# A decoder layer on one core: half-chunk decays in the scan, ACT's scaling one step ahead, and a reordered last MLP norm and start

## The diff under test

- The decay product works on half chunks. A new constant matrix `pair_con` picks, by four small products, rows in which the high and the low part of a token's log decay stand on neighbouring partitions; one product per half then sums both parts. Per step there are three 128 x 512 products in place of four, and POOL's `affine_select` writes 1,024 columns in place of 2,048. The pairs are formed once, ahead of the scan, by PE and ACT.
- dt*x of the next step is made by ACT in eight small scalings, after the square of the gated row, and no longer by DVE; it has two buffers. The copy of C and B for a step is made one step earlier.
- DVE's two passes on the state (decay, add) become eight small fused instructions, one per head.
- In front of the attention, POOL waits for the last MLP norm before it takes the second keys remainder; the queries of the last block are transposed and split earlier.
- At the start, two of the four first tiles are squared by DVE, the first block of x is normalised before the weights are split, and ACT splits the second pair of weight columns after the input. PE runs spare products (`keep_warm`): 7 and 2 at the start, 5 ahead of the scan.

```diff
+        at = [0]
+        a_upper = carve(parts, at, 2, SSM_HEADS, HALF)
+        a_pairs = carve(parts, at, TILES, 2, SSM_HEADS)
...
# POOL
-                nc.gpsimd.tensor_copy(a_step, log_parts[:, tile]).then_inc(a_copied, 1)
+                nc.gpsimd.tensor_copy(a_step, a_pairs[:, tile].bitcast(f32)).then_inc(a_copied, 1)
...
             keys_remainder(0)
             out_rstd(mlp, BLOCKS - 1)
+            pool.wait_ge(mlp.normed, TILES)
             keys_remainder(1)
...
# ACT
+            def weigh_input(n, b, tile):
+
+                act_e.wait_ge(xdt_ready, n)
+                need(act_e, intra_filled, n - 1)
+                need(act_e, xw_ready, n - 1)
+                for h in range(SSM_HEADS):
+                    weighed = nc.scalar.mul(xdt[b][:, h, :], xtok[:, tile, h * HEAD_DIM:(h + 1) * HEAD_DIM],
+                                            dt[:, tile, h:h + 1])
+                weighed.then_inc(xdt_ready, 1)
...
-                    need(act_e, gain_filled, n - 1)
-                    nc.scalar.copy(cb_step[:, b], cb[:, tile]).then_inc(cb_copied, 1)
...
+                    def weigh_following():
+                        if not (isinstance(n, int) and n == TILES - 1):
+                            weigh_input(n + 1, 1 - b, following[1])
+                            need(act_e, gain_filled, n)
+                            nc.scalar.copy(cb_step[:, 1 - b], cb[:, following[1]]).then_inc(cb_copied, 1)
...
# DVE
-                        dve.wait_ge(xw_ready, n)
-                    nc.vector.tensor_tensor(xdt, xtok[:, tile, :].rearrange("p (h e) -> p h e", h=SSM_HEADS),
-                                            per_head(dt[:, tile, :], HEAD_DIM), ALU.mult).then_inc(xdt_ready, 1)
...
-                        dve.wait_ge(state_decayed, n)
-                        nc.vector.tensor_tensor(state[:, 1 - b], bank(5).rearrange("p (h e) -> p h e", e=HEAD_DIM),
-                                                state[:, 1 - b], ALU.add).then_inc(state_ready, 1)
-                    need(dve, state_ready, n - 1)
-                    nc.vector.tensor_tensor(state[:, b], state[:, b], per_head(edges[:, 1, tile, :], HEAD_DIM), ALU.mult) \
-                        .then_inc(state_decayed, 1)
+                        for h in range(SSM_HEADS):
+                            update = nc.vector.scalar_tensor_tensor(state[:, 1 - b, h, :], state[:, 1 - b, h, :],
+                                                                    edges[:, 1, last[1], h:h + 1],
+                                                                    bank(5)[:, h * HEAD_DIM:(h + 1) * HEAD_DIM],
+                                                                    ALU.mult, ALU.add)
+                        update.then_inc(state_ready, 1)
...
-            add_bias_low(1), add_bias_low(2)
+            add_bias_low(1)
+            query_low(BLOCKS - 1)
+            add_bias_low(2)
...
+            norm_first_x()
             dve.wait_ge(vec_loaded, 16)
             dve.wait_ge(win_conv_loaded, 16)
             split_win_low(range(KD))
-            norm_first_x()
...
# PE
+            def keep_warm(k, count):
+
+                spare = v_sb[0].rearrange("p h e -> p (h e)")
+                for _ in range(count):
+                    nc.tensor.matmul(bank(k, DIM), spare[:, 0:P], spare[:, 0:DIM], start=True, stop=True)
+
+            pe.wait_ge(memory_set, 2)
+            keep_warm(7, 7)
             transpose_input(0)
+            keep_warm(7, 2)
...
+            pe.wait_ge(z_drained, TILES)
+            keep_warm(0, 5)
             pe.wait_ge(log_decay_ready, 1)
...
+            for half in range(2):
+                at, width = half * TILES * SSM_HEADS, TILES * SSM_HEADS
+                last = product(bank(3)[:, at:at + width], [(pick[:, half, part, :], log_parts[:, :, part, :])
+                                                           for part in range(2)])
+            last.then_inc(pairs_filled, 1)
...
-                    for h in range(2):
-                        heads = slice(h * SSM_HEADS // 2, (h + 1) * SSM_HEADS // 2)
-                        last = product(bank(h), [(later_high, a_upper[:, part, heads, :]) for part in range(2)])
-                    last.then_inc(decay_filled, 1)
+                    whole = a_step[:, 0, :].unsqueeze(2).broadcast_to([P, SSM_HEADS, HALF])
+                    product(bank(0), [(later_half[:, 0, :], a_upper[:, 0])])
+                    product(bank(1), [(later_half[:, 0, :], whole), (later_half[:, 1, :], a_upper[:, 1])]) \
+                        .then_inc(decay_filled, 1)
...
-            queries(1), queries(2)
+            queries(1)
+            pe.wait_ge(mlp.summed, TILES)
+            transpose_query(BLOCKS - 1)
+            queries(2)
...
                 if n == 0:
-                    pe.wait_ge(mlp.summed, TILES)
-                    transpose_query(BLOCKS - 1)
-                if n == 1:
                     queries(BLOCKS - 1)
```

More of the change, by code:

```diff
@@ L97 @@
 CON_COLS = _at
+PAIR = {}
+_at = 0
+for _name, _n in [("pick", 2 * 2 * P), ("later_half", 2 * P)]:
+    PAIR[_name] = slice(_at, _at + _n)
+    _at += _n
+PAIR_COLS = _at
+HALF = P // 2
 def steps(engine, first, count, peeled=1, last=0):
@@ L186, in decoder_program @@
         mlp_gu_low = sb("mlp_gu_low", KD, (2 * MLP_FULL + 1) * P, dtype=f32r)
-        later_high = sb("later_high", P, dtype=f32r)
         keys = [sb(f"keys{b}", GROUPS, GROUP_HEADS, CTX, life=split_stage) for b in range(BATCH)]
@@ L221, in decoder_program @@
         gatedT_high = sb("gatedT_high", INNER // P, P, dtype=f32r, life=scan)
-        gatedT_low = sb("gatedT_low", INNER // P, P, dtype=f32r, life=scan)
         scan.close()
-        work = sb("work", 2 * CONV_TILES * BLOCK + 2 * SSM_HEADS + (3 + 1) * TILES * SSM_HEADS, life=early)
+        work = sb("work", 2 * CONV_TILES * BLOCK + (3 + 1) * TILES * SSM_HEADS, life=early)
         parts = sb("parts", 2 * KD * BLOCK, dtype=f32r, life=early)
+        later_half = sb("later_half", 2, P, dtype=f32r, life=early)
+        a_step = sb("a_step", 2, SSM_HEADS, dtype=f32r, life=early)
         at = [0]
@@ L242, in decoder_program @@
         decay = carve(work, at, SSM_HEADS, P)
-        xdt = carve(work, at, SSM_HEADS, HEAD_DIM)
+        xdt = [carve(work, at, SSM_HEADS, HEAD_DIM), carve(work, [INNER], SSM_HEADS, HEAD_DIM)]
         xd = carve(work, at, SSM_HEADS, HEAD_DIM)
@@ L252, in decoder_program @@
         at = [2 * CONV_TILES * BLOCK]
-        a_step = carve(work, at, 2, SSM_HEADS)
         edges = carve(work, at, 3, TILES, SSM_HEADS)
@@ L265, in decoder_program @@
         at = [0]
-        a_upper = carve(parts, at, 2, SSM_HEADS, P)
+        a_upper = carve(parts, at, 2, SSM_HEADS, HALF)
+        a_pairs = carve(parts, at, TILES, 2, SSM_HEADS)
+        gatedT_low = carve(parts, at, INNER // P, P)
         log_parts = hs[:, 0, 0:2 * TILES * SSM_HEADS].rearrange("p (t a h) -> p t a h", a=2, h=SSM_HEADS)
+        pair_con = hs[:, 1:BLOCK_TILES, :].rearrange("p t d -> p (t d)")
+        pick = pair_con[:, PAIR["pick"]].rearrange("p (u a n) -> p u a n", u=2, a=2)
+        later_pair = pair_con[:, PAIR["later_half"]].rearrange("p (u n) -> p u n", u=2)
+        assert PAIR_COLS <= (BLOCK_TILES - 1) * DIM
         early.close()
@@ L312, in bank @@
             return psum[:, 512 * k:512 * k + n]
-        decay_psum = psum[:, 0:SSM_HEADS * P].rearrange("p (h t) -> p h t", t=P)
+        decay_psum = psum[:, 0:SSM_HEADS * P].rearrange("p (u h t) -> p u h t", u=2, t=HALF)
+        pairs_filled, pairs_ready = sem("pairs_filled"), sem("pairs_ready")
         con_loaded, vec_loaded, kv_loaded = sem("con_loaded"), sem("vec_loaded"), sem("kv_loaded")
@@ L326, in decoder_program @@
         win_high_ready, win_low_ready = sem("win_high_ready"), sem("win_low_ready")
-        later_ready, hT_split = sem("later_ready"), sem("hT_split")
+        hT_split = sem("hT_split")
         wout_folded = sem("wout_folded")
@@ L346, in decoder_program @@
         y_decayed, y_skipped, y_summed = sem("y_decayed"), sem("y_skipped"), sem("y_summed")
-        state_decayed, state_ready = sem("state_decayed"), sem("state_ready")
+        state_ready = sem("state_ready")
         gated_ready, gated_squared = sem("gated_ready"), sem("gated_squared")
@@ L503, in _ @@
                         .then_inc(v_rows_loaded, 16)
+            sp.wait_ge(hT_filled, KD * BLOCKS)
+            sp.dma_start(pair_con, d["pair_con"]).then_inc(con_loaded, 16)
             sp.wait_ge(conv_filled, CONV_TILES * BLOCKS)
@@ L651, in spread_decay, with weigh_state @@
                 need(pool, decay_filled, n)
-                nc.gpsimd.tensor_copy(a_step, log_parts[:, tile]).then_inc(a_copied, 1)
+                nc.gpsimd.tensor_copy(a_step, a_pairs[:, tile].bitcast(f32)).then_inc(a_copied, 1)
                 wait_alone(pool, a_copied, n + 1)
-                nc.gpsimd.affine_select(out=a_upper.rearrange("p a h t -> p (a h) t"),
```

(97 more changed lines are left out.)

## The computation

```python
# mixer: rmsnorm, in_proj, causal conv + silu, then for each token, 8 heads of 64, state 128
def step(h, inputs):
    dA_t, dt_t, B_t, x_t, C_t = inputs          # dA = exp(dt * A)
    dBx = jnp.einsum('bh,bn,bhp->bhpn', dt_t, B_t, x_t)
    h = h * dA_t[:, :, None, None] + dBx
    y = jnp.einsum('bhpn,bn->bhp', h, C_t)
    return (h, y)
y = y + D[None, None, :, None] * x
y = rmsnorm(y * jax.nn.silu(z), ssm_norm_w) @ out_proj_w.T
# layer
x = _layernorm(x + mixer_and_mlp(x))
x = _layernorm(x + cross_attention(x, ctx_1024))   # 16 heads, 77 context rows
x = _layernorm(x + int8_ffn(x))
```

## Where the time went without the edit

| what | before |
|---|---|
| time, median of 3 | 577.4 us |
| the profiled execution | 574.48 us |
| its span | 572.8 us |
| PE busy | 510.1 us (89%) |
| DVE busy | 391.4 us (68%) |
| ACT busy | 271.5 us (47%) |
| POOL busy | 239.3 us (42%) |
| chain that ended last | PE 70%, DVE 13%, ACT 5%, POOL 5%, issue 4% |
| 0 to 14 us: PE busy | 2.09 us |
| 95 to 113 us: PE busy, granted clock | 12.85 us, 0.72 |
| 127 to 222 us (scan): PE, DVE, POOL, ACT busy | 90.74, 87.57, 83.49, 40.16 us |
| 337 to 358 us: PE, DVE busy, granted clock | 11.05, 19.05 us, 0.78 |

### Its profile

The page is one execution under the profiler, slowest core; times in us unless marked ns, Lnnn a source line. Parts: engine busy times, 40 slices in busy tenths (PEclk is TensorE's granted clock), DMA queues, the critical chain, the costliest instruction groups (busy, mean ns, idle before and its releaser), DMA issues.

```text
span 572.8 us, 8960 instructions
## 1 busy us (share of the span) xinstructions
PE 510.1 (89%) x3140; PEld 434.4 (76%) x3140; DVE 391.4 (68%) x672; ACT 271.5 (47%) x533; POOL 239.3 (42%) x233
## 2 busy tenths in 40 slices
PE   1988899599999996899999993799999989999994
PEld 1877788466777775689889882699899868888884
DVE  2738865677999999756854778777897454646333
ACT  5786467634444446653431662556655342314140
POOL 1442022899998885434341452000520033334151
PEclk9998999699999998899999996899999999999998
DMA  8100320200000003300000000000000000101011
GB/s 313 41 2 2 35 34 2 101 1 1 0 0 0 0 0 106 151 0 1 2 1 1 1 0 1 0 2 2 1 2 1 1 0 2 38 1 38 1 37 37
DMA packets 12172, 13.70 MB, mean 24 GB/s; under 512 B 5482, under 2 KB 10346, under 8 KB 11882
## 3 DMA queue, kind: packets, MB, share of 16 engines
q1 hardware_dynamic: 12138, 13.25, 7.4%
HBM read 10.35 MB, written 2.26 MB: 22 GB/s over the span
## 4 chain that ended last, share of the span: by engine, by line
PE 70%; DVE 13%; ACT 5%; POOL 5%; issue 4%; DMA 1%; DVEq 0%; POOLq 0%; SPq 0%; ACTq 0%
PE psum L1513 50%; PE psum L1833 6%; PE psum L1708 4%; PE psum L1820 3%; DVE stream L1325 2%; DVE q_pairs L1395 2%; DVE work L1238 2%; PE psum L1554 1%; DMA wide<-in_win 1%; POOL work L670 1%; PE psum L1722 1%; ACT psum L925 1%; PE psum L1596 1%; POOL act_low L724 1%; DVE hT_low L1129 1%
## 5 line engine op out<-in xcount | busy, mean ns | idle before, releaser
L724 POOL TENSOR_TENSOR act_low<-late,act_high 128x512 fp32r<-128x512 f32 x44 | 57.0, 1295 | 71.0 <-ACT act_high L970 71.0
L962 ACT ACTIVATE late<-psum 128x512 f32<-128x512 f32 (+1 forms) x48 | 28.6, 597 | 81.4 <-PE psum L1513 81.2
L1339 DVE TENSOR_TENSOR late<-late,psum 128x512 f32<-128x512 f32 x44 | 30.0, 685 | 42.5 <-PE psum L1513 39.8
L1154 DVE SCALAR_TENSOR_TENSOR work<-psum,vec,work 128x509 f32<-128x509 f32 (+2 forms) x72 | 48.3, 739 | 0.0
L538 POOL TENSOR_SCALAR block_in_rstd<-cross_mean_var 128x4 f32<-128x4 f32 x4 | 0.8, 194 | 107.0 <-DVE cross_mean_var L1454 106.8
L970 ACT CAST act_high<-late 128x512 fp32r<-128x512 f32 (+1 forms) x48 | 29.5, 615 | 31.3 <-PE psum L1513 23.8
L1046 ACT ACTIVATE prob<-prob 128x616 f32<-128x616 f32 x32 | 23.0, 718 | 42.0 <-DVE prob L1420 42.0
L1708 PEld LDWEIGHTS psum<-work 128*128 128x128 f32 x256 | 29.8, 191 | 14.7 <-DVE work L1238 12.8
L1310 DVE TENSOR_TENSOR late<-psum,stream 128x256 f32<-128x256 f32 x32 | 13.4, 423 | 40.0 <-PE psum L1513 33.3
L1833 PEld LDWEIGHTS psum<-values,probT 128*128 128x128 f32 (+1 forms) x320 | 36.9, 191 | 3.6 <-ACT probT L1039 3.5
L1513 PE MATMUL psum<-work 128*128 128x512 f32 (+2 forms) x86 | 37.0, 532 | 2.9 <-ACT work L923 2.1
(11 more groups left out here) (218 smaller groups left out, 1594.4 us busy)
## 6 DMA issues: line engine op xcount, KB each, us to landing
stream<-in_x SPq DMA_DIRECT2D x4, 512.0 KB, 7.8
out<-late SPq DMA_DIRECT2D x4, 512.0 KB, 2.9
ffn_gu<-in_ffn_gu SPq DMA_DIRECT2D x1, 1536.0 KB, 8.5
mlp_gu<-in_mlp_gu SPq DMA_DIRECT2D x1, 1408.0 KB, 5.9
wide<-in_win SPq DMA_DIRECT2D x1, 768.0 KB, 5.7
mlp_down<-in_mlp_down SPq DMA_DIRECT2D x1, 768.0 KB, 4.2
ffn_down<-in_ffn_down SPq DMA_DIRECT2D x1, 768.0 KB, 9.8
keys<-keys SPq DMA_DIRECT2D x4, 154.0 KB
```

Source lines behind the costliest of these rows:

```text
L724: nc.gpsimd.tensor_tensor(act_low[:, m, :], act[:, m % 2, :], act_high[:, m, :].bitcast(f32), ALU.subtract).then_inc(p.act_ready, 1)
L962: nc.scalar.activation(silu_gate[0:rows, m % 2, :], bank(2 + 2 * (m % 2))[0:rows], ACT.Silu) \
L1154: nc.vector.scalar_tensor_tensor(conv[:, m + u, shift:], psum[:, at + 512 * u:at + 512 * u + BLOCK - shift], conv_w[:, conv_place[m + u], ...
L1339: nc.vector.tensor_tensor(act[:, m % 2, :], silu_gate[:, m % 2, :], bank(3 + 2 * (m % 2)), ALU.mult) \
```

## Timing with the edit

Faster: a run takes 2.9% less time than it did.

The changed kernel takes 560.5 us (median of 4 runs, 558.1 to 562.9), the kernel before 576.7 us (4 runs, 575.7 to 579.3). The ratio is 0.9711, with a 95% interval of 0.9676 to 0.9746: it is 16 us faster.

The account below looks back on a forecast made before the run. The prediction held that the change acts where PE is not simply full. Norm and queries 7, scan 4.5, start 2 and entry 1.5 us sum to 15 us, giving 562 us, range 555 to 569 us.

Parts of the forecast that it names:

- The norm: Last MLP norm: with POOL held back, DVE's four tiles fall from 7.37 us to about 1.2 us, saving about 6 us.
- The sign: Last MLP norm: DVE's four tiles ended just as POOL's run of remainder and dequantisation ended.
- the query parts, which read PSUM: In front of the attention: POOL running beside the low parts of the queries was expected to cost little.
- The earlier last queries: In front of the attention: splitting the last queries earlier, while DVE would wait for PE and ACT, adds 1 us.
- The scan: Scan steps of 6.88 us: each gets 0.3 us shorter, over 15 steps 4.5 us.
- the product: Scan step: one decay product of four falls out of the chain, about 0.25 us.
- the earlier copy of C and B: Scan step: takes a small wait from PE, bringing the product's 0.25 us to 0.3 us a step.
- POOL's and DVE's relief: Scan: lies off the chain of decay product, exponential, mask, head products and projection; DVE's mask starts right after the exponential.
- The start: Kernel start: the norm of x, at 9.56 us behind the weights' split, can begin about 2 us earlier; 2 us carried through.
- The entry to the scan: Before the scan: warm clock and halved select save about 2 us, pairs' way gives about 0.5 us back: 1.5 us.

## Review

### Why the prediction was right, and where it was not

The main cause of the 16 us is POOL's run in front of the attention. In the kernel before, DVE's four passes of the last MLP norm stood still while POOL wrote a keys remainder and dequantised FFN weights: 7.37 us, where the passes take 1.38 us with POOL held back. With that one wait added to the kernel before, and nothing else, the way from the norm to the first score maximum shrank by 5.98 us, and the time fell by about 8 us (ratio 0.986, 0.979 to 0.994). With the wait alone taken out of the changed kernel the norm took 7.29 us again. The next largest causes are one PE product less in every step of the scan (3.6 us) and the earlier last queries (2.9 us).

- **The norm, 6 us predicted.** Right, in mechanism and size: 5.98 us. The sign was that the passes ended as POOL's run ended. The forecast that the query parts, which read PSUM, would not suffer beside POOL held too: four take 3.10 us either way.
- **The earlier last queries, 1 us predicted.** Too small. With the old order put back, the way into the attention grew by 2.89 us. The prediction did not add up the waits that DVE has in the old order, 1.40 us for ACT's high parts and 1.36 us for ACT's biased queries, 2.76 us.
- **The scan, 0.3 us a step and 4.5 us in all predicted.** The number is nearly right, 5.1 us measured, but only part of its reasons. Right is the product: with a fourth decay product put back, the scan took 3.6 us longer, 0.25 us a step. Wrong is that the earlier copy of C and B takes a wait from PE in every step: from the eighth exponential to the sixteenth a step with four products took 6.88 us with the early copy and 6.87 us in the kernel before, with the late one. Wrong too is that POOL's and DVE's relief lies off the chain. In the kernel before that held from the sixth step on. In the second to the fifth step DVE had waited 1.25 to 1.27 us for POOL, its mask began 1.85, 1.46, 1.36 and 1.40 us after the exponential had begun in place of about 1.17 us, and these steps took 7.50, 7.16, 7.06 and 7.09 us. The remaining 1.5 us were gained there; in another execution with the scan of before, where the fourth and fifth step took only 6.89 and 6.88 us, it would have been 1.1 us. The prediction had read a single step of the later kind. With dt*x put back on DVE, the mask of the changed kernel came no later, so it is not that; POOL's select, which fell from 2.28 to 1.15 us a step in the traces, is the likely cause, but it was not put back alone.
- **The start, 2 us predicted.** Within what the executions show, but the profile after has 1.2 us. The first product waits for the first block of x and for the weights. When the weights landed at about 8 us, it began at 10.9 to 11.2 us in three other executions of forms of the changed kernel, 2.7 to 3.0 us ahead of the 13.85 us of before; in the profile after they landed at 9.75 us and it began at 12.66 us. The prediction took the moved norm as the gain, 9.56 to about 7.5 us, and did not see that the landing is then next in line. It gave the spare products no price at the start. With the weights landed at about 7.8 us in both, an execution with them began its first exponential at 106.91 us and one without them at 110.15 us (PE's first product alone, at 10.88 and 11.62 us, shows only a small part of this).
- **The entry to the scan, 1.5 us predicted.** Wrong. The stretch from the ready log decays to the first exponential was 5.10 us and is 5.04 us. PE does stay at the full clock (granted clock 0.50, the lower of its two levels, before from 105 to 113 us, and 1.00, the upper one, after from 102 to 110 us; values between are means of both), and the decay products end 3.8 us earlier in the span. But ACT has an exponential of the edges with its table load, token copies, and the copy of C and B to do first, and those set the first exponential, 0.8 us after PE's last decay product. In the kernel before this queue ended at 112.34 us and PE's products at 112.39 us, so there were only 0.05 us to gain on PE. Without the spare products the stretch took 5.93 us, as ACT then waited 0.85 us for the slower pair products. The failed step was to price PE's products without asking what ACT had queued ahead of the exponential.

The sum came out at 562 us against 560.5 us measured partly because the entry (1.4 us too much) and the queries (1.9 us too little) made up for each other. That is luck, and so is the scan's sum, where a wait that was not there stood in for one that was not seen.

The traces also differ by things that the change does not set. In the profile before, PE waited 1.77 us at 45.8 us and then worked from 48 to 52 us at a granted clock of 0.57; two groups of products took 1.97 and 1.71 us, after the change 1.16 and 0.87 us, which is 1.65 us. With POOL's wait taken out of the changed kernel, PE waited 1.75 us at the same place, and the clock stayed at 1.00. Without the spare products it stayed at 1.00 there too, behind a wait of 0.30 us. In the profile after it is the other way: behind a wait of 0.81 us at 396.5 us the 20 value products took 3.22 us in place of 2.38 us, and the clock from 400 to 410 us was 0.67. In the kernel before the same wait, of 0.82 us, left it at 1.00, and so it did in four of the other five executions of forms of the changed kernel. That fall made the next value products 3.2 us late, and the tiles behind them took 0.5 us of it back. The 2.7 us that are left are the loss between the second run of value products and the end; without them the two profiles would differ by an estimated 16.4 us. Between the scan and the last MLP norm the change loses 0.65 us, at the entry to the MLP; the granted clock there is 0.80 before (222 to 234 us) and 0.56 after (214 to 226 us), and what lowers it stays open.

### What to carry to other kernels

Where a short DVE pass takes the length of a POOL run beside it, and ends as POOL's instructions end, move the POOL work behind it: one wait was worth 6 us here, more than all the rewriting of the scan's arithmetic. In a loop whose chain goes round through PE, ACT and DVE, only what lies on the round counts: one product less gave 0.25 us in every step, while taking 0.68 us from DVE gave nothing that a trace shows. But look at the first steps as well as at a later one, for the round can go through another engine there: POOL held four early steps of this scan back by 1.1 to 1.5 us in all. And before a longer stretch is put down to an edit, compare the durations of PE's products in it: here the clock alone made two steps 1.2 us longer. Before pricing a faster producer, look at what the consumer's queue still holds ahead of it, and before adding up a change at the start, compare when the loads land in several executions.

### What the runs showed of the hardware

- DVE's `tensor_scalar` passes of 128 x 256 from SBUF to SBUF alternated with POOL's instructions: four passes ended with four POOL instructions, in two kernels (7.37 and 7.29 us), against 1.38 us for the four alone. PSUM-reading passes of DVE beside the same POOL run did not change (four in 3.10 us).
- The landing of the same weights, issued at 2.29 us in every kernel, varied from about 7.8 to 9.9 us between executions. In the profile after, PE waited 2.72 us ahead of its first product, and the products that followed soon ran slow (from 14.30 us two took 1.06 us, where two had taken 0.73 us), so the late landing cost more than itself in this execution.
- The granted clock in the rows is 1.00 for the first 14 us of the kernel before, yet its eight first transposes took 1.94 us, and 1.13 us in the changed kernel behind the spare products. Ahead of the first recorded fall, the durations tell the clock better than the column.
- The Trainium skill, page "TensorE: Matmul & The Clock Gate", section "What's actually happening", says that the same kernel can meet the clock gate differently from run to run. The traces agree, for forms of one kernel: behind the same wait of 0.8 us in the attention the clock fell in two executions (0.67 and 0.83 over 10 us) and stayed at 1.00 in six. Behind the same wait of 1.09 us in the first step of the scan it fell in two of six executions of forms of the changed kernel.
